# Token attention: scaling and mixing of probabilities on GpSimd, its four batches written out

## What was changed

GpSimd gets a function for this layer. As soon as the coefficients of a step are there, it multiplies the probabilities of both heads (all columns) and the windows of both heads by their coefficients, and then adds each window to its probabilities: six passes a step. VectorE's four passes for it (two tensor_scalar, two scalar_tensor_tensor) are gone, and TensorE's transposes wait for GpSimd, each head for its own. The loop of the layer over the batches is written out on all engines, so that the four batches stand one after the other in the program.

```diff
needs_experts = False
     lanes = ()
     prepares = False
+    written_out = False
     pe = act = dve = pool = sp = None
 
     def before(self, e, M, which, sem):
@@ -1706,6 +1707,7 @@
 
 class TokenAttention(Layer):
     prepares = True
+    written_out = True
     SCALE = 1.0 / 8.0
     RING = 4
     TURNED = (4, 5, 7)
@@ -1811,8 +1813,8 @@
                 c, m = self.STEPS[r]
                 if c != self.FIRST and m > 0:
                     self.pe_values(e, M, L, b, c + 1, m)
-                e.wait_ge(*L.dve(f"mixed{r}", b))
                 for o in range(2):
+                    e.wait_ge(*L.pool(f"mixed{r}{'eo'[o]}", b))
                     u = 2 * r + o
                     if u >= 3:
                         e.wait_ge(*L.act(f"turned{(u - 3) // 2}{'eo'[(u - 3) % 2]}", b))
@@ -1923,6 +1925,19 @@
     def act_mix(self, e, M, L, b, c):
         e.wait_ge(*L.pe(f"values{c}", b))
         e.activation(self.mix[:, :, c * P:(c + 1) * P], M.ps[6][:, :].rearrange("p (m q) -> p m q", q=P), ACT.Copy).then_inc(*L.act.mark(f"mix{c}"))
+
+    def pool(self, e, M, L, b):
+        L.finished(e, b)
+        for r, (c, m) in enumerate(self.STEPS):
+            st, W, bw = self.stat[r % self.RING], (c + 1) * P, min(c + 1, 2) * P
+            pr, bd = self.prob[r % self.RING], self.band[r % self.RING]
+            e.wait_ge(*L.dve(f"coef{r}", b))
+            for o in range(2):
+                e.tensor_scalar(pr[o][:, 0:W], pr[o][:, 0:W], st[:, 12 + 2 * o:13 + 2 * o], None, ALU.mult).then_inc(*L.pool.mark(f"scaled{r}{'eo'[o]}"))
+                e.tensor_scalar(bd[:, o, 256 - bw:256], bd[:, o, 256 - bw:256], st[:, 13 + 2 * o:14 + 2 * o], None, ALU.mult)                    .then_inc(*L.pool.mark(f"scaled_window{r}{'eo'[o]}"))
+            for o in range(2):
+                e.wait_ge(*L.pool(f"scaled_window{r}{'eo'[o]}", b))
+                e.tensor_tensor(pr[o][:, W - bw:W], pr[o][:, W - bw:W], bd[:, o, 256 - bw:256], ALU.add).then_inc(*L.pool.mark(f"mixed{r}{'eo'[o]}"))
 
     def dve(self, e, M, L, b):
         L.finished(e, b)
@@ -1994,8 +2009,8 @@
             if old:
                 r = s - self.MIX
                 rc, rm = self.STEPS[r]
-                rst, rW, rbw = self.stat[r % self.RING], (rc + 1) * P, min(rc + 1, 2) * P
-                rpr, rbd = self.prob[r % self.RING], self.band[r % self.RING]
+                rst = self.stat[r % self.RING]
+                
 
             def maximum(o):
 
@@ -2007,10 +2022,6 @@
                 h = 2 * m + o
                 step(f"window{s}" if o else f"window{s}e", e.tensor_tensor_reduce(bd[:, o, 256 - bw:256], S[o][:, W - bw:W], M.k("band")[:, 256 - bw:256],
                                                                                1.0, self.sink[:, h:h + 1], ALU.add, ALU.max, st[:, 2 * o + 1:2 * o + 2]), False)
-
-            def scaled(o):
-
-                step(f"scaled{r}{'eo'[o]}", e.tensor_scalar(rpr[o][:, 0:rW], rpr[o][:, 0:rW], rst[:, 12 + 2 * o:13 + 2 * o], None, ALU.mult), False)
 
             if new:
                 e.wait_ge(*L.pe(f"scores{s}", b))
@@ -2026,24 +2037,14 @@
             if old:
                 e.wait_ge(*L.dve(f"inv_sum{r}", b))
                 step(f"coef{r}", e.tensor_tensor(rst[:, 12:16].rearrange("p (o n) -> p o n", n=2), rst[:, 12:16].rearrange("p (o n) -> p o n", n=2),
-                                                 self.g[:, rc * A_H + 2 * rm:rc * A_H + 2 * rm + 2, 1:3], ALU.mult), not new)
+                                                 self.g[:, rc * A_H + 2 * rm:rc * A_H + 2 * rm + 2, 1:3], ALU.mult), False)
             if new:
                 window(0)
-            if old:
-                e.wait_ge(*L.dve(f"coef{r}", b))
-                scaled(0)
             if new:
                 window(1)
-            if old:
-                scaled(1)
             if new:
                 e.wait_ge(*L.dve(f"window{s}", b))
                 step(f"bias{s}", e.tensor_scalar(st[:, 4:8], st[:, 0:4], -self.SCALE, None, ALU.mult), False)
-            if old:
-                e.wait_ge(*L.dve(f"scaled{r}o", b))
-                for o in range(2):
-                    step(f"mixed{r}" if o else f"mixed{r}e", e.scalar_tensor_tensor(rpr[o][:, rW - rbw:rW], rbd[:, o, 256 - rbw:256], rst[:, 13 + 2 * o:14 + 2 * o],
-                                                                                 rpr[o][:, rW - rbw:rW], ALU.mult, ALU.add), False)
         e.wait_ge(*L.pe("out", b))
         step("residual", e.tensor_tensor(M.x[:, b, :], M.x[:, b, :], M.ps[1][:, :], ALU.add), False)
 
@@ -2359,6 +2360,9 @@
                         e.wait_ge(experts_loaded, 3 * 16)
                     if layer.turns == 1:
                         work(e, M, L, 0)
+                    elif layer.written_out:
+                        for b in range(layer.turns):
+                            work(e, M, L, b)
                     else:
                         with e.Fori(0, layer.turns) as b:
                             work(e, M, L, b)
```

## The program it belongs to

```python
def attention(q, k, v, g, sink, causal, t, D=64):      # q: b h t d; k, v: b t d, shared by the heads
    scores = einsum('bhqd,bkd->bhqk', q, k) / sqrt(D)
    ps = softmax(where(causal, scores, NEG), -1)        # all tokens before (all blocks are selected)
    sel_out = einsum('bhqk,bkd->bhqd', ps, v)
    sw = causal & (qpos[:, None] - qpos[None, :] < 64)  # a window of 64 tokens, with a sink logit
    pw = softmax(concatenate([where(sw, scores, NEG), sink], -1), -1)
    sw_out = einsum('bhqk,bkd->bhqd', pw[..., :t], v)
    g = sigmoid(q @ w_gate + b_gate)
    g = g / clip(g.sum(-1, keepdims=True), 1e-06)
    return g[..., 0:1] * comp_out + g[..., 1:2] * sel_out + g[..., 2:3] * sw_out
```

## Where the time went without the edit

| | |
|---|---|
| time, median of 2 | 1638.72 us |
| profiled execution, its own time | 1627.6 us |
| its span, mean granted TensorE clock | 1625.8 us, 0.783 |
| PE busy | 1268.5 us (78%) |
| DVE busy | 810.6 us (50%) |
| ACT busy | 486.3 us (30%) |
| POOL busy | 234.4 us (14%) |
| chain that ended last | PE 60%, DVE 20%, issue 8%, ACT 7%, DMA 2%, POOL 2% |

### Profiler output for the unedited kernel

One profiled execution on the slowest core, in us unless ns is written; L12 is line 12 of the kernel. 1 busy time (PEld: TensorE's weight loads), 2 busy tenths in 40 slices (PEclk: granted clock), 3 DMA queues, 4 the chain that ended last, 5 costly groups with the idle time before them and its releaser, 6 DMA issues.

```text
span 1625.8 us, 19623 instructions
## 1 busy us (share of the span) xinstructions
PE 1268.5 (78%) x6552; PEld 858.8 (53%) x6552; DVE 810.6 (50%) x2228; ACT 486.3 (30%) x1223; POOL 234.4 (14%) x255
## 2 busy tenths in 40 slices
PE   3967867867878799956677589699968578776786
PEld 2534534534534688844334344588853266555574
DVE  1485495495495523335665562523326534344324
ACT  1265265265275023201010103113312232133332
POOL 1000000000000257510000000246630000200100
PEclk9669679679679589976786699669998657886557
DMA  9200000000000011120000000011120000001000
GB/s 346 94 1 1 0 0 1 0 0 1 0 0 1 26 35 49 40 61 0 1 0 0 0 0 0 26 25 43 48 69 1 0 7 7 1 21 34 0 14 27
DMA packets 25844, 39.89 MB, mean 25 GB/s; under 512 B 3488, under 2 KB 21920, under 8 KB 24736
## 3 DMA queue, kind: packets, MB, share of 16 engines
q1 hardware_dynamic: 20320, 27.32, 4.8%
q0 software_dynamic: 5440, 11.54, 2.7%
HBM read 25.22 MB, written 13.63 MB: 24 GB/s over the span
## 4 chain that ended last, share of the span: by engine, by line
PE 60%; DVE 20%; issue 8%; ACT 7%; DMA 2%; POOL 2%; DVEq 0%; SPq 0%; ACTq 0%; POOLq 0%
PE bank L513 4%; PE bank L500 4%; PE bank L517 4%; PE bank L1861 3%; PE bank L1768 2%; PE bank L1202 2%; PE bank L725 2%; PE bank L730 2%; PE bank L690 2%; PE bank L473 2%; PE bank L287 2%; PE bank L479 2%; DVE big L2008 2%; PE bank L1842 2%; PE bank L720 2%
## 5 line engine op out<-in xcount | busy, mean ns | idle before, releaser
L321 POOL TENSOR_TENSOR norm_cols<-norm_cols,consts 128x4 f32<-128x4 f32 x28 | 28.3, 1009 | 859.3 <-DVE norm_cols L331 859.3
L1861 PE MATMUL bank<-wide,tiles 128*128 128x512 f32 x160 | 86.9, 660 | 18.1 <-ACT tiles L1925 14.0
L513 PE MATMUL bank<-big,expert_gate 128*128 128x384 f32 (+1 forms) x256 | 91.7, 440 | 0.5 <-ACT big L548 0.5
L517 PE MATMUL bank<-big,expert_up 128*128 128x384 f32 (+1 forms) x256 | 90.5, 435 | 0.0
L444 POOL DMA_INDIRECT expert_rows<-wide,slot_index x80 | 77.9, 974 | 77.2 <-DVE wide L626 62.6
L1801 PE MATMUL bank<-tiles 64*128 64x512 f32 (+3 forms) x256 | 70.1, 639 | 24.1 <-DVE small L2008 24.1
L500 PEld LDWEIGHTS bank<-expert_out,tiles 128*128 128x128 f32 x640 | 82.6, 192 | 11.5 <-DVE tiles L638 1.9
L638 DVE TENSOR_TENSOR tiles<-h,bank 128x256 f32<-128x256 f32 (+1 forms) x86 | 41.8, 486 | 90.1 <-PE bank L517 45.8
L500 PE MATMUL bank<-expert_out,tiles 128*128 128x128 f32 x640 | 83.3, 275 | 1.1 <-DVE tiles L638 1.1
L432 POOL DMA_INDIRECT big<-h_tokens,slot_index x80 | 76.5, 956 | 41.7 <-issue 23.8
L558 ACT ACTIVATE h<-bank 128x256 f32<-128x256 f32 (+1 forms) x86 | 37.5, 436 | 89.2 <-PE bank L513 89.2
(11 more groups left out here) (468 smaller groups left out, 2774.6 us busy)
## 6 DMA issues: line engine op xcount, KB each, us to landing
expert_rows<-consts SPq DMA_DIRECT2D x2, 2048.0 KB, 11.2
wide<-expert_rows SPq DMA_DIRECT2D x16, 256.0 KB, 5.0
params<-in_params SPq DMA_DIRECT2D x1, 3250.5 KB, 18.5
consts<-in_consts SPq DMA_DIRECT2D x1, 2935.5 KB, 11.5
expert_gate<-in_wi_gate SPq DMA_DIRECT2D x1, 2048.0 KB, 17.5
expert_up<-in_wi_up SPq DMA_DIRECT2D x1, 2048.0 KB, 16.4
expert_out<-in_wo SPq DMA_DIRECT2D x1, 2048.0 KB, 20.0
h_tokens<-wide SPq DMA_DIRECT2D x8, 256.0 KB, 2.5
```

The source lines that it names most:

```text
L513: e.matmul(M.ps[g % 2][:, 0:hi - lo], M.expert_gate[:, x, f * P:(f + 1) * P], self.x_in[x % 2][:, lo:hi], start=True, stop=True)\
L517: e.matmul(M.ps[2 + g % 2][:, 0:hi - lo], M.expert_up[:, x, f * P:(f + 1) * P], self.x_in[x % 2][:, lo:hi], start=True, stop=True)\
L1861: e.matmul(M.ps[6][:, :], (self.v_even, self.v_odd)[o][:, j * P:(j + 1) * P], self.prob_t[c % 2][:, j, o, :, :], start=(j == 0 and o == 0) ...
```

## A guess before measuring

GpSimd's six passes a step were taken to bound the attention: 76 us lost over four batches, less 15 to 20 us from written-out batches and a less loaded TensorE, about +58 us. Forecast 1697 us, range 1640 to 1765 us.

## Measured

Slower: a run takes 6.1% more time than it did.

The changed kernel took 1729.11 us (median of 2 runs, 1721.71 to 1736.5) against 1638.72 us: a ratio of 1.0607, 95% interval [1.0526, 1.0688]. It is 90 us slower by the medians. The ratio compares the fast runs of both kernels and is not the quotient of these two medians, which is 1.055.

The account below looks back on a forecast made before the run.

Parts of the forecast that it names:

- the largest term: Attention steps: GpSimd's six passes become the limit, each batch loses 19 us, 76 us in all.
- the ring: Attention steps: four buffers that hold VectorE and ScalarE to GpSimd's pace; part of the 19 us lost a batch.
- That VectorE is full before the change and gives back little: Attention steps: VectorE fills 3.68 us, loses 1.6 us of passes; ScalarE's 3.2 us limits the gain to 0.5 us a step.
- The 30 us for it: Attention, 64 steps: the most VectorE's relief alone could give back, at about 0.5 us a step.
- The price of GpSimd's passes: Attention steps: six passes cost 5.1, 4.9, 4.6 and 3.7 us for 512, 384, 256 and 128 columns, 73 us a batch.
- The loss of a batch: Attention, each of four batches: 19 us lost, from GpSimd's 73 us against a loop of about 54 us.
- What written-out batches and TensorE give back: Attention batches: no loop arithmetic or branch, perhaps earlier waits, and a less loaded TensorE give back 15 to 20 us.
- The way to the other side: Attention steps: GpSimd needs 3.0 us, ScalarE's 3.2 us sets the pace, about 1605 us; faster by over 2% had chance 0.11.

Follow-up runs that it names:

- four related kernels: Kernel before with batches written out, 1610.12 us; changed kernel with one head on GpSimd, 1613.00 us; without window scaling, 1617.41 us; with tensor_tensor scaling, 1655.79 us.

## Review

### Why the prediction was right, and which of its terms were off

The prediction was 1697 us, 1640 to 1765 us, slower; the changed kernel measured 1729.11 us against 1638.72 us. The direction and the mechanism held, and the largest term was too small. The forecast of 58 us more is to be set against the 100.8 us by which the attention grew: that the whole kernel lost only about 90 us owes 10.6 us to the layers behind it, which vary between the kernels' traces and which no term had. For the number that was luck.

**The main cause.** GpSimd's six passes a step, not VectorE's work, set the pace of the attention after the change. In the 24.65 us of the four widest steps of the second batch GpSimd was busy for 24.65 us, and over its sixteen steps for 78.85 of 79.71 us, while a wide step went from 3.68 to 6.19 us. With the mixing left on VectorE and the batches written out the kernel took 1610.12 us, 0.991 [0.9859, 0.996] of the kernel before. Without two of the six passes it took 1617.41 us, and with the same passes in a cheaper form of instruction 1655.79 us. A batch got shorter by 24.4 us in the first and 22.6 us in the second, for 26.1 and 21.8 us less of GpSimd's busy time. A delay from the hand-over alone, which the ring spreads over four steps, would have given about 7 us a batch in the first. So it is the load on GpSimd that costs, not the hand-over.

**That VectorE is full before the change and gives back little.** Predicted: at most 0.5 us a step, since ScalarE needs 3.2 us. The bound was never reached, because GpSimd was slower than both; VectorE was busy for 44.7 of 98.7 us of the second batch's loop and tail after the change, where it had been for 53.4 of 70.6 us. The 30 us for it were too high in themselves: they took the 3.68 us of a wide step for all 64, while the 54 us of a loop of sixteen make 3.4 us a step, which by the same 3.2 us leaves about 11 us. And VectorE was full only in the wide steps: for 12.20 of 12.20 us there, but for 48.7 of 54.0 us of the whole loop. When the mixing of one head of each pair was left on VectorE and the other put on GpSimd, VectorE had 4.5 us less to do a batch than with all of it, and loop and tail stayed at 68.5 us against 68.6 us. In the narrower half of the steps TensorE was busy for 21 of 22.3 us there, so VectorE's relief could give little in them.

**The price of GpSimd's passes: the term that was mis-sized.** Predicted: a tensor_scalar reads one tensor and so lies below the line through two rows of before (0.68 us for 128 columns, 1.75 us for a tensor_tensor of 640), which made 5.1, 4.9, 4.6 and 3.7 us a step and 73 us a batch. Measured: 6.2, 5.7, 5.0 and 3.1 us a step, 79.7 us a batch. The tensor_scalar lay about on that line, 0.60 us against 0.68 us at 128 columns and 1.56 us against 1.48 us at 512, and it was the tensor_tensor that lay below (0.68 us for 256 columns against 0.95 us). The number of tensors read was the wrong guide. Nor was the line a firm one: its two rows are means of three calls of 0.59 to 0.82 us and of four of 1.26 to 2.24 us, and taken as it stands it would have given 91 us a batch, further from the 79.7 us than the estimate of 73 us was. The same multiplication as a tensor_tensor with the coefficient repeated over the columns took 1.04 us for 512 columns. The Trainium skill, GPSIMD Engine Reference, section 4.1 Engine selection, calls GpSimd's one-input work "roughly line-rate"; by that, as an estimate, a pass of 512 columns would take about as long as VectorE's, 0.48 us, and here it took 1.56 us, so the measurement decides.

**The loss of a batch.** Predicted: 19 us. Measured: loop and tail went from 70.9 to 99.3 us, 28.4 us. About 7 of the 9 us between the two are the price above; the other 2 to 3 us lie outside GpSimd's passes. The forecast set GpSimd's passes against the whole of the 54 us loop, but in the second batch the first pass came 6.9 us behind the loop's start, since the first coefficients had to be there, and behind the last pass 12.1 us were left, where 15.9 us had followed the steps before. Over four batches the loss is 113.5 us.

**What written-out batches and TensorE give back.** Predicted: 15 to 20 us. Measured: the three gaps between batches fell from 2.7 to 0.2 us, 7.5 us, and the fronts of the batches, the projections ahead of the steps, took 184.5 us in place of 189.7 us, 5.2 us. Their granted clock was 0.69 to 0.73 in place of 0.65 to 0.68 in the last three batches (1.0 is 2.4 GHz, 0.5 is 1.2 GHz), behind a stretch in which TensorE had been busy for 66.9 of 98.7 us. That is 12.7 us, a little under the term, and with it the attention is accounted for: 113.5 - 7.5 - 5.2 = 100.8 us. That the lighter load on TensorE gave the 5.2 us is not shown: in the four related kernels the fronts took 188.7 to 196.9 us, and with the cheaper form of instruction their clock was only 0.61 in the last three batches. Where VectorE keeps the mixing, writing out took 13.5 us off the attention: 7.8 us of gaps and 2.3 us a batch of loop and tail, less 3.4 us by which the fronts were longer. The 2.3 us came with a higher granted clock in one stretch of each batch, for which the cause is not shown.

**The way to the other side.** It said that a long run of passes might cost 0.5 us each, so that ScalarE would set the pace at 1605 us. The 96 passes of a batch averaged 0.82 us: those of 128 columns cost 0.40 to 0.62 us and those of 256 and more 0.63 to 1.58 us. Even at half the load, one head on GpSimd and one on VectorE, the kernel took 1613.00 us, a ratio of 0.989 to the kernel before, where writing out alone gave 0.991: no gain from it can be told from the noise.

### What to carry to other kernels

Before work moves to a slower engine, sum its passes for one step at that engine's own prices and compare the sum with the step of now, not with the busy share of the engine that is to be relieved: 6.2 us against 3.68 us decided this case, though GpSimd had been idle for 86% of the span. Where only a few calls of the engine are in the trace, price each form of instruction apart, look at the spread of its calls and not only at their mean, and carry a range: a line through one call of each of two forms gave 91 us a batch, a discount for the form that seemed simpler 73 us, and it was 79.7 us. And measure the parts of a change alone: writing the loop out took some 15 us off by itself, and stood inside a change that cost 90 us.

### What the runs showed of the hardware that was not expected

On GpSimd a float32 tensor_scalar with a coefficient per partition costs 0.28 us and 2.5 ns a column (1.56 us for 512); the same product as a tensor_tensor with the coefficient repeated over the columns costs 1.04 us for 512.

A small copy on VectorE seems to have been held by GpSimd for longer than one instruction. Timeline of the changed kernel (start us, us, instruction):

```profile
295.94 0.92 POOL L1937 TENSOR_SCALAR big<-big,small 128x256 f32<-128x256 f32 x1
...
296.48 1.68 DVE L2030 COPY big<-small 128x2 f32<-128x2 f32 x1 [3.20 <-PE bank L1803]
...
296.82 0.72 POOL L1940 TENSOR_TENSOR wide<-wide,big 128x256 f32<-128x256 f32 x1
...
297.51 0.63 POOL L1940 TENSOR_TENSOR xc<-xc,big 128x256 f32<-128x256 f32 x1
...
298.51 0.92 POOL L1936 TENSOR_SCALAR h<-h,small 128x256 f32<-128x256 f32 x1 [0.38 <-DVE small L2039]
```

A copy of two columns, 0.16 us in the trace of before and never over 0.17 us there, ends 1.68 us after its start, at 298.16 us, when GpSimd's third pass in a row has ended (298.14 us). GpSimd then idles for 0.38 us, since the coefficients on VectorE came late: each engine held the other up. It happened once in each batch at this place; all copies of this line together took 22.3 us where they had taken 10.5 us. Of the nine that took over 0.5 us, eight ended 0.02 to 0.03 us behind the end of a GpSimd pass. That the copy waited for GpSimd is what these ends suggest, and no run took the wait away by itself.

The granted clock of TensorE in the four widest steps was 0.56 while TensorE was busy for 11.76 of 24.65 us. In the wide steps of before, from 212.8 to 225.0 us, it was 0.75 while TensorE was busy for 9.01 of 12.20 us. So a smaller share of work went with a lower clock here, while the fronts of the last three batches had a higher one than before. The cause is not shown.
